# GAT messages: half of x[src] copied by ScalarE instead of loaded, and a second PSUM bank for the sums of heads

## The diff under test

Only two of the four copies of the values are loaded, into partitions 0 to 63; ScalarE copies them to partitions 64 to 127, one instruction of 64 partitions x 2048 elements per chunk, for the next chunk, placed after its copy of spread tile 1 (and before those of tiles 4 and 6). Both kinds of multiply wait for that copy instead of the loads. `ps_m` gets two banks that alternate by chunk, so that the first half of the heads waits for the scan two chunks back; the ring of spread tiles goes from seven banks to six.

```diff
-    RING = 7
+    RING = 6
...
-        ps_m = ps("m", [128, G, W])
+        ps_m = [ps(f"m{k}", [128, G, W]) for k in range(2)]
...
-                for h in range(4):
+                for h in range(2):
                     sp.dma_start(xr[k][32 * h:32 * h + 32, :, :], g.values[c].rearrange("(q f) e -> f q e", f=D)).then_inc(s[f"values_loaded{k}"], 16)
...
                 if half == 0:
-                    after(pe, s["scanned"], c)
+                    after(pe, s["scanned"], c - 1)
...
-                    last = pe.matmul(ps_m[32 * q:32 * q + 32, :, :], wm[:, half, :], wx[t][:, :], start=(half == 0), stop=(half == 1))
+                    last = pe.matmul(ps_m[c % 2][32 * q:32 * q + 32, :, :], wm[:, half, :], wx[t][:, :], start=(half == 0), stop=(half == 1))
...
-                dve.wait_ge(s[f"values_loaded{c % DEEP}"], 64 * (c // DEEP + 1))
+                dve.wait_ge(s["doubled"], c + 1)
...
-                scan_groups(dve, m, sc[c % 2], ps_m, sc[1 - c % 2], c).then_inc(s["scanned"], 1)
+                scan_groups(dve, m, sc[c % 2], ps_m[c % 2], sc[1 - c % 2], c).then_inc(s["scanned"], 1)
...
+            def double(c):
+                act.wait_ge(s[f"values_loaded{c % DEEP}"], 32 * (c // DEEP + 1))
+                act.activation(xr[c % DEEP][64:128, :, :], xr[c % DEEP][0:64, :, :], ACT.Copy).then_inc(s["doubled"], 1)
+
+            double(0)
...
                 for t in POOLS:
                     take_spread(c, t)
+                    if t == POOLS[0] and c + 1 < C:
+                        double(c + 1)
...
-                    pool.wait_ge(s[f"values_loaded{c % DEEP}"], 64 * (c // DEEP + 1))
+                    pool.wait_ge(s["doubled"], c + 1)
```

More of the change, by code:

```diff
@@ L1645, in gat_messages_step @@
         s = st.sems("state_zeroed", *[f"values_loaded{k}" for k in range(DEEP)], "shifted", "alpha_made",
-                    "first_made", "rest_made", "second_made", "third_made", "parts_moved0", "parts_moved1", "w_loaded", "w_ready",
+                    "first_made", "rest_made", "second_made", "third_made", "parts_moved0", "parts_moved1", "w_loaded", "w_ready", "doubled",
                     "spread", "spread_copied", "own_turned", "own_copied", "weighted", "weighted_pool", "heads_added", "scanned", "sums_turned", "sums_copied",
```

## The program it belongs to

```python
xl = (x @ Wl + bl).reshape(n, H, C)          # H = 8 heads, C = 32
...
alpha = p / (denom[dst] + 1e-16)             # one weight per edge and head
out = jax.ops.segment_sum(xl[src] * alpha[:, :, None], dst, num_segments=n)
return out.mean(axis=1) + bias
```

## Where the time went without the edit

| | before |
|---|---|
| time, median of 3 (us) | 5183.53 (5180.06 to 5191.65) |
| profiled execution: time / span (us) | 5193.64 / 5191.9 |
| mean granted TensorE clock | 0.853 |
| busy PE / DVE / ACT / POOL | 75% / 54% / 20% / 60% |
| multiply on VectorE, 128x512 | x390, mean 683 ns |
| multiply on GpSimd, 128x512 | x234, mean 1274 ns |
| scan on VectorE, 128x128, four a chunk | x312, mean 460 ns |
| copy of a spread tile on ScalarE, 128x512 | x234, mean 594 ns |
| loads of values, 256 KB each | x312 |
| store of sums, 320 KB each | x78 |

### One profiled run, no edit

How to read it: one execution, slowest core, us unless ns; L and a number is a source line. 1 busy time by engine, 2 the same in 40 slices (tenths; PEclk the granted TensorE clock), 3 DMA queues, 4 the chain that set the end, 5 groups by cost and what they waited for, 6 DMA issues and landing times. The chain is left out here.

```text
span 5191.9 us, 73027 instructions
## 1 busy us (share of the span) xinstructions
PE 3899.5 (75%) x27248; PEld 1909.1 (37%) x27248; DVE 2795.2 (54%) x5661; ACT 1042.3 (20%) x1792; POOL 3117.0 (60%) x3079
## 2 busy tenths in 40 slices
PE   4597368857668857678847649999689598597795
PEld 3243234422434422434422413333334344344343
DVE  8354345557435557445557357888555354354453
ACT  0022023333223333123333102111100000000000
POOL 7776167735367735367735367666167676476674
PEclk9798579979689979689979669999899799698896
DMA  4243134429324428334429222222033233232341
GB/s 143 55 99 75 21 55 73 74 46 210 77 55 75 72 54 209 70 58 73 72 58 212 58 45 49 50 47 45 17 96 100 56 97 82 54 97 68 85 104 32
DMA packets 720855, 404.73 MB, mean 78 GB/s; under 512 B 522053, under 2 KB 614316, under 8 KB 718972
## 3 DMA queue, kind: packets, MB, share of 16 engines
q1 hardware_dynamic: 627250, 350.20, 28.0%
q0 software_dynamic: 90208, 47.12, 7.1%
q10 hardware_dynamic: 3050, 2.81, 0.2%
HBM read 286.72 MB, written 105.43 MB: 76 GB/s over the span
## 5 line engine op out<-in xcount | busy, mean ns | idle before, releaser
L2726 PE MATMUL tag_hop_ps_p<-tag_hop_mask,tag_pick_table 125*128 125x512 bf16 x4368 | 983.5, 381 | 152.4 <-DVE tag_hop_mask L2665 152.4
L2642 POOL DMA_INDIRECT tag_hop_rows<-node_table,src_ids x832 | 857.0, 1030 | 361.1 <-issue 262.4
L1250 POOL DMA_INDIRECT gat_scores_rows<-node_table,src_ids x912 | 867.7, 951 | 298.1 <-issue 276.4
L2726 PEld LDWEIGHTS tag_hop_ps_p<-tag_hop_mask,tag_pick_table 125*128 125x128 bf16 x4368 | 425.0, 98 | 672.9 <-issue 203.1
L1904 POOL TENSOR_TENSOR gat_messages_weighted<-gat_messages_wide,gat_messages_values 128x512 f32<-128x512 f32 x234 | 294.1, 1274 | 463.3 <-ACT gat_messages_wide L1868 463.2
L2249 POOL DMA_INDIRECT equi_edges_rows<-node_table,src_ids x416 | 409.9, 985 | 181.1 <-issue 123.4
L1267 ACT ACTIVATE gat_scores_bent<-gat_scores_ps_u,gat_bsum 128x512 f32<-128x512 f32 x624 | 378.0, 688 | 425.7 <-PE gat_scores_ps_u L1352 425.7
L2447 DVE TENSOR_TENSOR equi_edges_prod<-equi_edges_ps_g,equi_edges_hidden 128x1024 f32<-128x1024 f32 x312 | 366.3, 1217 | 113.6 <-PE equi_edges_ps_g L2363 110.0
L1339 PE MATMUL gat_scores_ps_p<-gat_scores_mask,gat_scores_table 125*128 125x512 bf16 x1512 | 358.4, 386 | 0.0
L1818 DVE TENSOR_TENSOR gat_messages_weighted<-gat_messages_ps_a,gat_messages_values 128x512 f32<-128x512 f32 x390 | 253.4, 683 | 167.5 <-PE gat_messages_ps_a L1760 163.3
L1455 DVE SCALAR_TENSOR_TENSOR gat_scores_prod<-gat_scores_plc,pick_place,gat_scores_ps_p 128x512 f32<-128x512 bf16 x72 | 53.9, 748 | 476.5 <-PE gat_scores_ps_p L1339 382.7
(11 more groups left out here) (533 smaller groups left out, 6030.9 us busy)
## 6 DMA issues: line engine op xcount, KB each, us to landing
gat_messages_values<-gat_values SPq DMA_DIRECT2D x312, 256.0 KB
tag_hop_plc<-place_natural SPq DMA_DIRECT2D x52, 512.0 KB
sums_dram<-tag_hop_ob SPq DMA_DIRECT2D x104, 256.0 KB
tag_hop_grp<-group_natural SPq DMA_DIRECT2D x52, 500.0 KB
gat_sums<-gat_messages_ob SPq DMA_DIRECT2D x78, 320.0 KB
gat_scores_starts<-starts_dram SPq DMA_DIRECT2D x78, 256.0 KB
gat_values<-gat_scores_xs SPq DMA_DIRECT2D x78, 256.0 KB
gat_scores_rows<-node_table,src_ids POOLq DMA_INDIRECT x912
```

The source lines that it names most:

```text
L1250: pool.indirect_dma_start(rows[x % DEEP][:, r, :], None, m.table, bass.IndirectOffsetOnAxis(ap=m.src[:, c * T + r:c * T + r + 1], axis=0))\
L2642: pool.indirect_dma_start(rows[i % 2][:, r, :], None, m.table, bass.IndirectOffsetOnAxis(ap=m.src[:, 2 * i * T + r:2 * i * T + r + 1], axi ...
L2726: last = pe.matmul(ps_p[:, q, :], table[:, v, b * 128:(b + 1) * 128], mask[b][:, q, :], start=(b == 0 and v == 0), stop=(b == G1 - 1 and v ...
```

## A guess before measuring

The loop through the one bank of sums was taken as the bound; a new two-chunk loop of 5.6 us a chunk plus 0.4 for the clock gave 6.0 instead of 6.96, some 72 us less: 5112 us, range 5065 to 5155.

## Measured

Run time went down by 0.84%.

| | before | after |
|---|---|---|
| time, median (us) | 5187.59 (5180.06 to 5197.88) | 5145.27 (5142.38 to 5145.62) |
| ratio, 95% interval | | 0.9916 (0.9897 to 0.9935) |
| profiled span (us) | 5191.9 | 5143.4 |
| mean granted TensorE clock, whole kernel | 0.853 | 0.855 |
| loads of values, 256 KB each | x312 | x156 |

Before and after ran side by side again for this ratio, so the time before is a little off the one ahead of the prediction. The kernel is 42 us faster.

The account below looks back on a forecast made before the run.

Parts of the forecast that it names:

- The loop through the one bank: Per chunk, TensorE's heads wait 1.80 us for VectorE's scan of the sums; 6.39 us from heads to heads, bounding the step.
- The doubling takes 1.9 us: ScalarE's copy of 2048 elements, estimated from its copies of 128 and 512 elements at 0.83 ns per element.
- A loop over two chunks of 11.2 us, 5.6 a chunk: New loop from sums' copy through ScalarE's doubling, GpSimd's multiplies, heads and VectorE's multiplies to scan: 11.2 us, 5.6 per chunk.
- The low clock will still cost 0.4 us a chunk: TensorE's lower clock, which lengthens its matmuls, was to add some 0.4 us per chunk after the change.
- 6.0 us a chunk over the layer, 72 us in all: Chunk time after the change: about 6.0 instead of 6.96 us, some 72 us less over 78 chunks.
- The halved loads: DMA engines, busy at 0.97, lose half of the load traffic: 512 of 1,344 KB per chunk.
- The ring of six banks doesn't bind: Ring of spread tiles: each tile it reuses is read earlier than the loop needs it, so no cost.
- The strongest way to slower: ScalarE's doubling at 4.5 us, from shared SBUF or a late load: 6.9 us a chunk plus clock, near 5210 us; slower 0.07.

## Afterwards

### Why the prediction was right, and where its sum was off

The main cause of the 42 us is the second bank for the sums of heads. With the two banks alone, all four copies still loaded, the kernel took 5138.51 us against 5187.27 us before (ratio 0.9896, 0.9872 to 0.9920); with the ring of spread tiles cut from seven to six alone it took 5186.62 us, no difference. The bank lets TensorE add the first heads of a chunk while VectorE still scans the sums of the one before; the 1.80 us in which TensorE waited for that scan are gone, and a chunk in which nothing else happens fell from 6.39 us to 5.44 and 5.79 in turn.

- **The loop through the one bank was the limit: right.** I named it at 6.39 us a chunk at the full clock. Loading half and doubling on ScalarE without the second bank left the kernel at 5199.15 us, 0.25% slower than before, though the DMA share fell from 0.97 to 0.48.
- **The doubling takes 1.9 us: right.** It measured 1909 ns. The Trainium skill, ScalarE: Activation LUTs, section "What ACT_TABLE_LOAD costs", gives 186 ns and 0.833 ns an element for an activation with immediate scale and bias, which is an estimate of 1892 ns for 2048; the trace agrees within 1%.
- **A loop over two chunks of 11.2 us, 5.6 a chunk: right, but another stands close behind it.** The loop goes from a scan over the sums' copy, the doubling and GpSimd's multiplies to the scan two chunks on. Where nothing else happens, chunks take 5.79 and 5.44 us, 11.23 for two, and that path fills them, with TensorE waiting for GpSimd's multiply in every second chunk. But with the doubling cut to 128 elements they still take 5.43: a loop of one chunk, which I had not seen, goes from scan over turned sums, two spreads, the second half of the heads, a spread and two multiplies to the next scan. The bank frees the first half of the heads only; the second half still stands between two scans. The doubling adds just 0.18 us a chunk to that. So I would have got 5.4 us, and nearly the same time, without any doubling in the sum.
- **The low clock will still cost 0.4 us a chunk: wrong.** The granted clock rose from 0.92 (2730 to 2890 us before) to 0.99 in the third layer, with TensorE busy 91% instead of 74%. Next to nothing was lost to it: with the preparing of weights taken out of the loop, a layer took 5.64 us a chunk, the 5.6 of the loop and no more.
- **6.0 us a chunk over the layer, 72 us in all: this is the term that was mis-sized.** The third layer took 6.26 us a chunk instead of 6.96, 0.70 us less and not 0.96, and the other two a little less; over the kernel that is 48 us by the profiled spans and 42 us by the medians. What I had left out is the preparing of the weights in pieces, which makes the 0.65 us between 5.61 and 6.26. That the measured time still fell into the range is in part luck: 0.4 us for a clock that didn't come stood in for most of it. The preparing costs much in chunks of 5.6 us: with it taken out of the loop the kernel took 5093.87 us, 51 us less. With only its twelve moves a piece taken out it took 5116.81 us, so 28 us are the moves, which keep SyncE busy for 7.5 to 8.6 us while the store and the loads wait behind them, and 23 us are the arithmetic: ScalarE's exponential and copies, which stand ahead of the copies that GpSimd needs, and VectorE's subtractions; the two were not told apart. How much of this the kernel before paid already was not run; in its third layer, the three chunks with moves take 7.2, 7.3 and 7.4 us, no more than many others of its chunks.
- **The halved loads count at the start of a layer: not in the sum.** Before, the second piece's moves stood behind eight loads (3.90 us of issue) and TensorE waited 2.97 us for them; with four loads ahead of them this wait is gone. The first two chunk periods of the three layers together fell from 52.9 to 42.1 us, 11 of the 48; with the loads halved and one bank of sums kept they fell to 44.7.
- **The ring of six banks doesn't bind: right for the old pace**, by the kernel before with that ring alone, 5186.62 us. For the new pace it isn't shown: by the profile of the whole kernel the matmuls of the spreads now wait 11.7 us for ScalarE's copies, which free the ring's tiles, and in the kernel before for none.
- **The strongest way to slower, a doubling of 4.5 us instead of 1.9, did not come.** But the doubling did cost through ScalarE's list: with 128 elements copied instead of 2048 the kernel took 5107.36 us, 38 us less. 0.18 us a chunk of this, 14 us in all, is the steady loop; the other 24, by subtraction, must lie in the other chunks; that they are those in which ScalarE also prepares weights or catches up after a late store is argued, not shown. In return it took the loads off the DMA engines: with the banks alone, DMA share 0.97, ScalarE waited 41.0 us in one layer for stores to land, with the doubling 9.0. The two nearly cancel: full change 0.9916 (0.9897 to 0.9935), banks alone 0.9896 (0.9872 to 0.9920), a difference that these runs don't resolve. The doubling was not what made the kernel faster.

### What to carry to other kernels

When a wait is taken out of a loop, add up the work that happens only in some rounds (here a piece of weights, every sixth chunk) and compare it with the idle time that the shorter round will have: twelve moves and six passes of ScalarE and VectorE cost 51 us where the rest of the chunk took 5.6, and the moves hardly showed in chunks of 6.96 us. Look for the next loop of the same length in one round before you look for loops over two. And issue order on a DMA queue is work too: twelve small transfers in a row, issued ahead of a store, kept it back for 4.25 us after its data were complete. That costs time wherever somebody waits for the store.

### What the runs showed of the hardware that I had not expected

- Twelve moves of 48 KB took SyncE 7.5 to 8.6 us to issue, 0.62 to 0.71 us each, where two loads of 256 KB took 0.88 us, 0.44 each, and the store that stood alone in the following chunk 0.34.
- ScalarE's copy of 64x2048, beside VectorE's and GpSimd's multiplies on the same SBUF, took 1908 to 1919 ns in all 78 cases, and the multiplies hardly changed (VectorE 683 to 680 ns, GpSimd 1274 to 1299 ns on the mean).
- More work per time on TensorE went with a higher granted clock: 0.92 before, 0.99 after, over the same stretch of the third layer.
